# Forty-six added matrix products on TensorE in the last batch of a fused embedding, attention and mixture-of-depths block

### What is the reference?

```python
h = tok(x)                                   # [16, 512, 256]
# attention, on z = layernorm(h)
qk, v, gate = silu(z @ Wqk.T + bqk), silu(z @ Wv.T + bv), silu(z @ Wg.T + bg)
quad_q, lin_q, quad_k, lin_k = map(rope, heads(qk * gamma + beta))
quad = relu(quad_q @ quad_k.T / 64 + bias) ** 2 @ v      # in groups of 64 tokens
lin = lin_q @ (lin_k.T @ v / 512)
h = h + ln2((gate * (quad + lin)) @ Wo.T + bo)
# mixture of depths, on y = layernorm(h)
scores = y @ w_router
weights, idx = sigmoid(top_256(scores)), top_idx
out = h + y;  out[idx] += weights * (gelu(y[idx] @ W1 + b1) @ W2 + b2)
```

### What does the change do?

A helper `keep_running(bank, count)` issues `count` products of `ones` (128x128) with 512 columns of the V weights into a whole PSUM bank, without any wait or semaphore; nothing reads them. It is called at six places of the last batch: 7 products ahead of `outs`, 6 between `outs` and `selected_T`, 9 between `selected_T` and `ff1` of batch 14, 14 between the first and second part of `ff2` of batch 14 and 5 behind the second, and 5 between `picked` and `ff1` of batch 15.

```diff
+            def keep_running(bank, count):
+                for _ in range(count):
+                    pe.matmul(ps[:, bank, :], ones[:, :], w_v[0][:, 0, :], start=True, stop=True)
+
...
+                if last:
+                    keep_running(5, 7)
                 outs(b, 0)
                 outs(b, 1)
                 outs(b, 2)
                 outs(b, 3)
                 if last:
+                    keep_running(5, 6)
                     selected_T(b - 1, more=False)
+                    keep_running(5, 9)
                     ff1(b - 1, 0)
                     project(b, 0)
                     project(b, 1)
                     for g in (1, 2, 3):
                         ff1(b - 1, g)
-                    ff2(b - 1, (0, 1))
+                    ff2(b - 1, (0,))
+                    keep_running(2, 14)
+                    ff2(b - 1, (1,))
+                    keep_running(2, 5)
                     return
...
             picked(BATCHES - 1)
+            keep_running(2, 5)
             for g in range(FC // 2):
                 ff1(BATCHES - 1, g)
```

### What did one profiled run look like?

One profiled execution on the slowest core, in us unless ns is written; L12 is line 12 of the kernel. 1 busy time (PEld: TensorE's weight loads), 2 busy tenths in 40 slices (PEclk: granted clock), 3 DMA queues, 4 the chain that ended last, 5 costly groups with the idle time before them and its releaser, 6 DMA issues. The chain is left out here.

```text
span 816.8 us, 16521 instructions
## 1 busy us (share of the span) xinstructions
PE 768.8 (94%) x5214; PEld 692.0 (85%) x5214; DVE 590.8 (72%) x1558; ACT 609.6 (75%) x1128; POOL 289.7 (35%) x335
## 2 busy tenths in 40 slices
PE   7887999999999999999999999999999999999765
PEld 6577798998989898898989898898889899897765
DVE  4576769687786868777686968777686967777371
ACT  3664869787787978788786978788696978778242
POOL 2212415233341525334351524334251523434023
PEclk9798899999999999999999999999999999999888
DMA  5410211313120221213020122212021121312012
GB/s 178 165 53 8 81 52 47 105 35 116 32 92 26 73 77 47 103 34 116 24 99 28 50 100 47 103 34 93 30 82 61 47 103 34 116 29 97 26 40 91
DMA packets 25865, 56.60 MB, mean 69 GB/s; under 512 B 3891, under 2 KB 12659, under 8 KB 25844
## 3 DMA queue, kind: packets, MB, share of 16 engines
q0 software_dynamic: 9920, 32.88, 13.2%
q1 hardware_dynamic: 15924, 23.45, 8.7%
HBM read 26.86 MB, written 29.46 MB: 69 GB/s over the span
## 5 line engine op out<-in xcount | busy, mean ns | idle before, releaser
L404 POOL TENSOR_TENSOR rstd<-arg,neg_half 128x4 f32<-128x4 f32 x48 | 59.3, 1235 | 325.6 <-DVE arg L813 198.0
L427 POOL DMA_INDIRECT by_rank<-rec,slot x64 | 62.7, 980 | 66.4 <-ACT rec L535 40.3
L278 PE MATMUL ps<-ys_hi,w_hi 128*128 128x256 f32 x256 | 75.6, 295 | 10.1 <-DVE ys_lo L851 10.1
L586 ACT ACTIVATE act<-ps,early 128x256 f32<-128x256 f32 x128 | 53.0, 465 | 36.6 <-PE ps L280 31.6
L395 POOL DMA_INDIRECT rows<-in_table,ids_now x68 | 72.0, 1058 | 19.0 <-issue 18.2
L278 PE MATMUL ps<-w_o_hi,v_or_gated_hi 128*128 128x256 f32 x256 | 73.9, 289 | 2.7 <-issue 2.7
L1243 PE MATMUL ps<-w_hi,hid_hi 128*128 128x256 f32 x256 | 72.5, 283 | 3.8 <-DVE hid_lo L856 3.8
L280 PE MATMUL ps<-w_o_lo,v_or_gated_hi 128*128 128x256 f32 x256 | 74.0, 289 | 0.0
L279 PE MATMUL ps<-w_o_hi,v_or_gated_lo 128*128 128x256 f32 x256 | 74.0, 289 | 0.0
L1284 PEld LDWEIGHTS ps<-attnT,v 128*128 128x128 f32 x512 | 68.2, 194 | 5.5
L1243 PE MATMUL ps<-w_lo,hid_hi 128*128 128x256 f32 x256 | 72.2, 282 | 0.0
(11 more groups left out here) (176 smaller groups left out, 2642.1 us busy)
## 6 DMA issues: line engine op xcount, KB each, us to landing
sel<-by_rank SPq DMA_DIRECT2D x16, 514.0 KB, 3.7
out<-rec SPq DMA_DIRECT2D x16, 512.0 KB, 2.9
rec<-in_w_w SPq DMA_DIRECT2D x4, 512.0 KB, 7.5
rows<-in_table,ids_now POOLq DMA_INDIRECT x68, 3.8
by_rank<-rec,slot POOLq DMA_INDIRECT x64
late<-in_late SPq DMA_DIRECT2D x1, 640.0 KB
v<-in_w_v SPq DMA_DIRECT2D x1, 512.0 KB, 5.7
v<-in_w_g SPq DMA_DIRECT2D x1, 512.0 KB, 6.5
```

The source lines that it names most:

```text
L278: eng.matmul(o, lhs[0], rhs[0], start=start, stop=False, skip_group_check=shared)
L404: done(pool.tensor_tensor(rstd[i][:, :], arg[i][:, :], neg_half[:, :], ALU.pow), f"rstd{i}")
L427: pool.indirect_dma_start(by_rank, bass.IndirectOffsetOnAxis(ap=slot[:, t:t + 1].bitcast(mybir.dt.uint32), axis=0), rec[:, t, :], None,).t ...
L586: done(sc.activation(act[:, g % 2, TOP * (f % 2):TOP * (f % 2) + TOP], ps[:, 5 + 2 * (g % 2), half(f)], ACT.Gelu_apprx_tanh, bias=b_1[:, f ...
```

### How long did it take before?

| | before |
|---|---|
| median of 3 runs | 817.13 us (817.0 to 817.37) |
| profiled execution: time, span | 818.63 us, 816.8 us |
| mean granted TensorE clock | 0.969 |
| TensorE (PE) busy in the span | 768.8 us, 94% |
| VectorE, ScalarE, GpSimd busy | 72%, 75%, 35% |
| PE busy and granted clock, 735 to 745 us | 10.00 of 10 us, 1.00 |
| 745 to 755 us | 8.17 of 10 us, 0.87 |
| 755 to 760 us | 3.62 of 5 us, 0.92 |
| 760 to 765 us | 2.20 of 5 us, 0.76 |
| 765 to 770 us | 5.00 of 5 us, 0.56 |
| 770 to 775 us | 5.00 of 5 us, 1.00 |
| 775 to 780 us | 3.95 of 5 us, 1.00 |
| 780 to 785 us | 2.20 of 5 us, 0.81 |
| 785 to 790 us | 3.72 of 5 us, 0.51 |
| 790 to 810 us | 15.00 of 20 us, 1.00 |

### What was predicted before the run?

The last batch was taken as a chain through all engines, with TensorE on it only from 763.45 to 773.34 us. 817.1 - 2.6 = 814.5 us, 8 times in 10 between 813.4 and 815.9 us.

### Did it help?

The kernel needs nearly the same time, 0.31% less.

The kernel with the 46 fillers takes 815.35 us (median of 20 runs, 812.79 to 817.25), the kernel before 818.19 us beside it (20 runs, 816.11 to 820.72): ratio 0.9969, 95% interval 0.9959 to 0.9979, that is 2.5 us or 0.31% faster. The forecast was 814.5 us from 817.1 us, a ratio of 0.9968. The 20 runs fall into two groups, 11 of 812.79 to 815.35 us and 9 of 816.40 to 817.25 us; the traced execution (816.82 us) is one of the second, and what parts the two is not shown.

The account below looks back on a forecast made before the run.

Parts of the forecast that it names:

- The size of the gain: First part of ff1 of batch 14 and output projection: 27 products at 0.121 us instead of 0.219 us, 2.6 us less.
- That it is the clock: From 763.45 us, behind two waits: TensorE has half its clock for 27 products, and the full clock with the waits filled.
- the fillers fit: Last batch's waits, at full clock: 7 take 1.7 of 1.83 us, 9 take 2.2 of 2.62, 14 take 3.4 of 3.85.
- the case feared: Waits ahead of ff1: clock stays low, fillers cost 0.44 us each, ff1 1.3 us later, 821 us; chance of slower 0.05.
- the second slow stretch: From 782.80 us: delays only ff2 of batch 14 and the score transposes, while VectorE is still splitting y; worth 0.
- The risk at the picks: Selection: TensorE waits more between picks and may lose the clock; about 0.7 us of that is hidden by the transfers.
- the tail keeps its length: End of the last batch: everything from the projection's statistics moves forward equally, and the tail of transfers keeps its length.

### Why was the prediction right?

Main cause: with the waits of the last batch filled, TensorE has its full clock when the first part of ff1 of batch 14 and the output projection of batch 15 are released. VectorE's statistics wait for the end of these 60 products, which take 7.25 us in place of 9.89 us. From the start of ff1 to the first statistics it took 7.2 and 7.3 us in two traces of the kernel before and 4.5 to 4.6 us in all four traces that had the 22 fillers of 512 columns ahead of it. What stands behind moved forward with it, but for 0.2 us lost in the tail, and the kernel became 2.5 us faster (ratio 0.9969, interval 0.9959 to 0.9979).

- The size of the gain. Forecast: 27 products at 0.219 us instead of 0.121 us, 2.6 us. Measured in the trace: 2.64 us. The granted clock from 765 to 770 us went from 0.56 to 1.00. That TensorE comes back at half its clock from waits between bursts of products is what the Trainium skill describes in "TensorE: Matmul & The Clock Gate", section "HAM oscillation — how this bites in real kernels"; the trace agrees, with 0.56 behind waits of 1.56 and 2.62 us. By the way in which the Trainium skill prices it in the same section, the slow time times one half, an estimate would be 5.9 x 0.5 = 2.95 us; the rows decide for 2.64 us, since a product of 256 columns stands 0.121 us from the next at the full clock and not at half of 0.219 us.
- That it is the clock. Fillers of 64 columns in the same 46 places left 7.19 us from ff1 to the statistics, with ff1 starting at the low level, and a ratio of 0.9996 (0.9971 to 1.0020). Instructions in the queue are not enough; they have to keep the clock up.
- That the fillers fit. Forecast: 7 in a wait of 1.83 us, 9 in 2.62 us, 14 in 3.85 us. Measured: 0.21, 0.53 and 0.58 us of these waits are left, so the case feared, fillers at the low clock that push ff1 of batch 14 back, did not come about. (The 2.6 us by which 14 and 5 fillers at the low clock were to delay the score transposes come out of the rows as some 3.2 us: 14 x 0.44 - 3.85 and 5 x 0.44 - 1.28, the last being the wait ahead of those transposes. The forecast does not rest on it.) The 5 behind the selection were forecast to fit a wait of 1.5 us at the full clock, about 1.2 us; they ran at the low one and took 1.95 us. They ended in time all the same: ff1 of batch 15 started 4.0 us after the result of batch 14 (3.0 us before), and it did so too in the trace with only the 22 fillers ahead of the projection, which has none there.
- That the second slow stretch is worth nothing. From the statistics to the result of batch 14 it takes 22.28 to 22.30 us in all eight traces (the kernel before twice, the kernel after, five variants of it), with the clock at 0.51 to 0.81 or at full between them. Without the 19 fillers in that stretch the kernel was not slower (ratio 0.9947, interval 0.9928 to 0.9965). They could be left out.
- The risk at the picks, the products by which TensorE selects the rows of batch 15. Forecast: with the products ahead of them quicker, TensorE waits more between the picks and may lose its clock, and some 0.7 us of that is hidden. It did: there are three waits of 0.28 to 0.56 us where there was one of 0.53 us, and the granted clock is 0.66 from 790 to 795 us where it was 1.00. The path from the result of batch 14 to that of batch 15 became 0.2 us longer (15.09 against 14.89 us), and its last wait is now for TensorE instead of the transfer. The forecast that the tail keeps its length missed by that 0.2 us. What the forecast had not priced is that the 5 fillers behind the picks hold this so small: without them it took 16.50 and 16.55 us in two traces, with them 15.08 and 15.09 us. So the change brings a loss of its own of 1.6 to 1.7 us and pays for most of it with its last 5 fillers. That the sum came out to about 0.1 us in spite of it is in part luck. Where the clock held through the picks, in the trace with only the fillers behind the projection, the path took 14.54 us: 0.55 us more were to be had.

What stays open: with only the 24 fillers behind the projection the kernel should have kept its time, and the runs had a ratio of 0.9974 (0.9957 to 0.9992), that is 2.1 us faster. Its trace's last batch shows 1.3 us of it, 0.95 us of that ahead of its fillers, where they cannot act. The kernel before, measured against itself, gave 0.9987 (0.9970 to 1.0004). Likewise the kernel with only the 22 fillers ahead of the projection had a ratio of 0.9962 (0.9944 to 0.9979), although the last batch of its traced execution gained only 1.2 us; in how many executions the clock is lost at the picks was not measured. Without the 19 fillers in the middle the kernel was about 2 us faster in both pairs that allow the comparison (0.9947 against 0.9969, and, without the last 5 fillers, 0.9962 against 0.9989), with nearly the same distances in the last batch; the reason is not known. The distances in the traces carry the cause, the ratios of the parts do not rank them.

### What carries over to other kernels?

Price a filler by the stretch behind it: count the products that run at the low clock and stand on the path to the end, multiply by the difference of the two spacings in the trace, and check that the fillers end before the wait does. Slow stretches behind which another engine is still busy are worth nothing, here 0 of about 2.4 us by which 24 products and four transposes of the second stretch ran slower. Look also at the place where the accelerated work ends, since the earlier TensorE is done, the longer it waits next, and there it can lose the clock again, as it did in five of the six traces with added products.

### What did the runs show that was not expected?

- The clock fell at the picks with waits of only 0.28, 0.55 and 0.56 us between short pairs of products (granted 0.51 from 791 to 792 us in the trace after). With only the 24 fillers behind the projection the same three waits, 0.28, 0.56 and 0.56 us, left it at 1.00. So these waits can cost the clock and need not.
- The moment at which it goes and comes back differs between executions: it came back 5.9 us after the start of ff1 of batch 14 in a trace of the kernel before, and 2.7 us after it in the trace with only the fillers behind the projection, the same program up to there. In the second it had also gone sooner, behind a wait of 3.18 us ahead of the transposes of the selected tokens, which was 1.56 us in the first. The wait of 1.83 us ahead of the attention outputs is the same in both; in the first the clock fell behind it (0.50 from 753 to 754 us), in the second it stayed full. The Trainium skill says in "TensorE: Matmul & The Clock Gate", section "What's actually happening", that the number of slow products at the start of the same kernel varies from run to run; these two traces, of a stretch late in the kernel, agree, with 27 and 12 slow products.
- A product of 64 columns is hardly cheaper than one of 256: 7 of them took 0.86 us, 0.12 us each at the full clock, where those of 256 columns stand 0.121 us apart. At the low clock 9 took 2.11 us, 0.23 us each.
